# A dynamic convolution with batch norm: the last stage written out unit by unit, with more of it read during the last sample

## The edit

Three units and the first halves of two more (16.8 MB) are read during the last sample: half of unit 0 into the pooling slots of `arena`, units 1 and 2 into `ahead`, then the other half of unit 0 into `x_tile`, and halves of units 3 and 4 into the slots of `head` and `rest` that the last tile but one has left. The last stage has no loops any more. The first half of unit 0 is written in two parts, and the outputs of the last two units have places of their own in `ahead`. The last sample's statistics are aggregated in two steps, and scale and shift are computed by unit instead of by channel. At the start, the sums of sample 0 are written out without a loop, the small inputs are issued from ScalarE's queue between them, and 16 instead of 12 warm-up matmuls run. Cut to its core:

```diff
-    WARM = 12
+    WARM = 16
...
-        norm_tile = arena[:, :, :].rearrange("p (s k) (w r c f) -> p s f r (k w) c", s=RING_OUT, r=2, f=2, c=X)
-        flat_tile = arena[:, :, :].rearrange("p (s k) x -> p s (k x)", s=RING_OUT)
+        out_half = [arena[:, 2 * i:2 * i + 2, :].rearrange("p s x -> p (s x)") for i in range(2)]
...
+        early_half = {(0, 0): arena[:, 2:4, :].rearrange("p s x -> p (s x)"), (0, 1): flat_x[:, 0:UNIT // 2]}
+        for unit, tensor in ((3, head), (4, rest)):
+            for half in range(2):
+                early_half[unit, half] = tensor[:, half, :, :].rearrange("p w c -> p (w c)").bitcast(F32)[:, 0:UNIT // 2]
...
+        def steps_until(n):
+
+            return sum(6 if m == 0 else 4 for m in range(n))
+
+        def writes_until(half, n):
+
+            return sum(2 if m == 0 and half == 0 else 1 for m in range(n))
...
-            sp.dma_start(k_raw[:, :, :, :], kernels.rearrange("k o i u v -> (k o) i u v")).then_inc(kernels_loaded, 16)
...
+            def raw_of(n, pieces):
+
+                b, u = n // UNITS, n % UNITS
+                i = b // (B // 2)
+                src = raws[i][b - i * B // 2, QUAD * G * u:QUAD * G * (u + 1), 0:TILES * STRETCH]
+                return src.rearrange("(c q) (t h x) -> c h t q x", c=QUAD, t=TILES, h=pieces)
+
+            def read(n, only=None):
+                slot = (n - 1) % RING_IN
+                src = raw_of(n, 1)
+                for c in range(QUAD) if only is None else [only]:
+                    dst = read_tile[slot][c:P:QUAD, :].rearrange("p (q x) -> p q x", q=G)
+                    sp.dma_start(dst, src[c, 0, :, :, :]).then_inc(read_loaded[slot], 16)
+
+            def read_half(n, half, only=None):
+                src = raw_of(n, HALVES)
+                for c in range(QUAD) if only is None else [only]:
+                    dst = early_half[n, half][c:P:QUAD, :].rearrange("p (q x) -> p q x", q=G)
+                    sp.dma_start(dst, src[c, half, :, :, :]).then_inc(half_loaded[n, half], 16)
...
+            def last_sample(b):
+
+
+                early = [(0, 0, c) for c in range(QUAD)] + [(n, None, c) for n in (1, 2) for c in range(QUAD)]
+                for t in range(TILES):
+                    tile(b, t, t % 2, [])
+                    if t == 2:
+                        sp.wait_ge(pool_summed, CI * B)
+                        sp.wait_ge(w_sum_chain, W_SUM_STEPS * B)
+                        for i in range(2):
+                            sp.wait_ge(raw_written[i], 16 * TILES // 2)
+                    if 2 <= t < 2 + len(early):
+                        n, half, c = early[t - 2]
+                        if half is None:
+                            read(n, c)
+                        else:
+                            read_half(n, half, c)
...
-            for s in range(2):
-                sp.wait_ge(raw_written[s], 16 * TILES // 2)
-            for s in range(RING_IN):
-                if s == 1:
-                    sp.wait_ge(w_sum_chain, W_SUM_STEPS * B)
-                if s == 2:
-                    sp.wait_ge(pair_done, PAIRS * B * TILES)
-                read(0, s, s, 0)
...
+            sp.wait_ge(rest_ready, B * TILES)
+            read_half(0, 1)
+            sp.wait_ge(pair_done, PAIRS * (B * TILES - 1))
+            read_half(3, 0)
+            read_half(4, 0)
+            sp.wait_ge(pair_done, PAIRS * B * TILES)
+            read_half(3, 1)
+            read_half(4, 1)
+            for i in range(2):
+                sp.wait_ge(raw_written[i], 16 * B * TILES // 2)
+            for n in range(1 + RING_IN, ALL_UNITS - 1):
+                sp.wait_ge(normalised, steps_until(n - RING_IN + 1))
+                read(n)
+
+            n = ALL_UNITS - 1
+            sp.wait_ge(normalised, steps_until(n - RING_IN + 1))
+            src = raw_of(n, HALVES)
+            for half in range(HALVES):
+                signal = last_half_loaded if half else read_loaded[(n - 1) % RING_IN]
                 for c in range(QUAD):
+                    dst = read_tile[(n - 1) % RING_IN][c:P:QUAD, :].rearrange("p (q h x) -> p h q x", q=G, h=HALVES)
+                    sp.dma_start(dst[:, half, :, :], src[c, half, :, :, :]).then_inc(signal, 16)
+            for half in range(HALVES):
+                sp.wait_ge(out_written[half], 16 * writes_until(half, ALL_UNITS - 2))
+            sp.wait_ge(tail_written, 16 * TAIL_WRITES)
...
-            with act.Fori(0, CI // 4 - 1) as u:
-                for s in range(4):
-                    act.wait_ge(first_loaded[s], 16 * u + 16)
-                    sum_channel(4 * u + s, s)
-            for s in range(4):
-                act.wait_ge(first_loaded[s], 4 * CI)
-                if s < 3:
-                    sum_channel(CI - 4 + s, s)
+
+            params = [(watt[:, :, :], w_att), (batt[:, :], b_att), (gam[:, :], gamma), (bet[:, :], beta)]
+            for c in range(CI):
+                act.wait_ge(first_loaded[c % 4], 16 * (c // 4) + 16)
+                if c < CI - 1:
+                    sum_channel(c, c % 4)
+                if c == 0:
+                    act.dma_start(k_raw[:, :, :, :], kernels.rearrange("k o i u v -> (k o) i u v")).then_inc(kernels_loaded, 16)
+                if 4 <= c < 4 + len(params):
+                    to, of = params[c - 4]
+                    act.dma_start(to, of.partition_broadcast(P)).then_inc(params_loaded, 16)
...
+            for n in range(ALL_UNITS):
+                b, u = n // UNITS, n % UNITS
+                slot = (n - 1) % RING_IN
+                tail = n - (ALL_UNITS - 2)
                 for half in range(HALVES):
+                    if (n, half) in early_half:
+                        act.wait_ge(half_loaded[n, half], 16 * QUAD)
+                        source = planes(early_half[n, half], WIN // 2)
+                    else:
+                        if half == 0:
+                            rounds = sum(1 for m in range(1, n + 1) if (m - 1) % RING_IN == slot and (m, 0) not in early_half)
+                            act.wait_ge(read_loaded[slot], 16 * QUAD * rounds)
+                        elif n == ALL_UNITS - 1:
+                            act.wait_ge(last_half_loaded, 16 * QUAD)
+                        rows = slice(WIN // 2 * half, WIN // 2 * (half + 1))
+                        source = planes(read_tile[slot], WIN)[:, :, :, rows, :]
+                    if tail >= 0:
+                        act.wait_ge(normalised, steps_until(n))
+                        to = ahead[:, tail, UNIT // 2 * half:UNIT // 2 * (half + 1)]
+                    else:
+                        to = out_half[half]
+                        if n > 0:
+                            act.wait_ge(out_written[half], 16 * writes_until(half, n))
+                        elif half == 1:
+                            act.wait_ge(normalised, done)
+                    parts = 2 if tail == 1 or (n == 0 and half == 0) else 1
+                    dst = out[b, QUAD * u:QUAD * (u + 1), :, :].rearrange("c (t h k r) x -> h k t c (r x)", t=TILES, h=HALVES, k=parts)
+                    rows = WIN // 2 // parts
+                    for k in range(parts):
                         for f in range(2):
+                            nc.scalar.activation(natural(to)[:, f, :, rows * k:rows * (k + 1), :],
+                                                 source[:, f, :, rows * k:rows * (k + 1), :], ACT.Relu,
+                                                 bias=unit_shift[:, u:u + 1], scale=unit_scale[:, u:u + 1]).then_inc(normalised, 1)
+                            done += 1
+                        act.wait_ge(normalised, done)
+                        act.dma_start(dst[half, k, :, :, :], to[:, UNIT // 2 // parts * k:UNIT // 2 // parts * (k + 1)]).then_inc(
+                            tail_written if tail >= 0 else out_written[half], 16)
...
+            pair_stats(B * TILES - 1, TILES - 1, 0, 1)
+            aggregate(B - 1, 0, CHUNKS - 2, PAIRS * TILES * B - 1)
+            pair_stats(B * TILES - 1, TILES - 1, 1, 1)
+            aggregate(B, CHUNKS - 2, CHUNKS, PAIRS * TILES * B)
...
+            nc.vector.tensor_scalar(spread[:, 1, :], unit_of[:, :], total[:, 0:1], None, ALU.mult).then_inc(dev_ready, 1)
             dve.wait_ge(meansum_ready, 1)
-            link(nc.vector.tensor_copy(own[:, 0:1], ps[:, 0, 0:1]))
-            link(nc.vector.tensor_tensor(own[:, 1:2], total[:, 0:1], own[:, 0:1], ALU.subtract))
-            link(nc.vector.tensor_tensor(own[:, 2:3], own[:, 1:2], own[:, 1:2], ALU.mult))
-            link(nc.vector.tensor_tensor(own[:, 3:4], own[:, 2:3], total[:, 1:2], ALU.add))
-
-
-            quarter = same_channel[:, :, 0]
-            link(nc.vector.tensor_scalar(by_channel[:, 3, :], quarter, own[:, 3:4], None, ALU.mult))
-            nc.vector.tensor_scalar(by_channel[:, 4, :], quarter, total[:, 0:1], None, ALU.mult).then_inc(dev_ready, 1)
+            link(nc.vector.tensor_tensor(own[:, 0:1], total[:, 0:1], ps[:, 0, 0:1], ALU.subtract))
```

(175 more changed lines are left out.)

4 lines of the change are left out of this document (removed).

## What the kernel has to compute

```python
pooled = x.mean(axis=(2, 3))
att = jax.nn.softmax(pooled @ w_att.T + b_att, axis=1)
k_comb = jnp.einsum('bk,koiuv->boiuv', att, kernels)

def conv_one(xi, wi):
    return lax.conv_general_dilated(xi[None], wi, window_strides=(1, 1), padding='SAME', dimension_numbers=('NCHW', 'OIHW', 'NCHW'))[0]
out = jax.vmap(conv_one)(x, k_comb)
mean = out.mean(axis=(0, 2, 3))
var = out.var(axis=(0, 2, 3))
scale = (gamma * lax.rsqrt(var + EPS))[None, :, None, None]
out = (out - mean[None, :, None, None]) * scale + beta[None, :, None, None]
return jnp.maximum(out, 0.0)
```

## Baseline

| what | before |
|---|---|
| time, median of 3 runs | 4216.43 us |
| the profiled execution's own time, and its span | 4216.23 us, 4214.4 us |
| TensorE busy | 2879.9 us (68%) |
| VectorE busy | 2387.5 us (57%) |
| ScalarE busy | 2719.5 us (65%) |
| HBM read, written | 838.06 MB, 536.87 MB |
| chain that ended last | PE 68%, DMA 15%, ACT 5% |

### Profiler output for the unedited kernel

How to read it: one execution, slowest core, us unless ns; L and a number is a source line. 1 busy time by engine, 2 the same in 40 slices (tenths; PEclk the granted TensorE clock), 3 DMA queues, 4 the chain that set the end, 5 groups by cost and what they waited for, 6 DMA issues and landing times.

```text
span 4214.4 us, 45197 instructions
## 1 busy us (share of the span) xinstructions
PE 2879.9 (68%) x12346; PEld 2321.1 (55%) x12346; DVE 2387.5 (57%) x2233; ACT 2719.5 (65%) x1829; POOL 4.5 (0%) x14
## 2 busy tenths in 40 slices
PE   1999999999999999999999999999100000000000
PEld 1888888888878888888888888888100000000000
DVE  1787878888888787888878878888200000000000
ACT  7777777777777777777777776555444444444444
POOL 0000000000000000000000000000000000000000
PEclk9999999999999999999999999999655555555555
DMA  9988888898898888889888887656999999999999
GB/s 366 310 291 298 287 295 294 275 310 290 285 301 290 297 284 298 293 276 308 292 293 292 290 297 237 208 194 222 404 429 428 428 428 428 428 428 428 429 428 404
DMA packets 319180, 1376.50 MB, mean 327 GB/s; under 512 B 55985, under 2 KB 56241, under 8 KB 204721
## 3 DMA queue, kind: packets, MB, share of 16 engines
q1 hardware_dynamic: 262992, 839.21, 57.8%
q10 hardware_dynamic: 56160, 537.00, 31.8%
HBM read 838.06 MB, written 536.87 MB: 326 GB/s over the span
## 4 chain that ended last, share of the span: by engine, by line
PE 68%; DMA 15%; ACT 5%; another core or an unknown queue 5%; issue 3%; SPq 2%; ACTq 1%; DVE 0%; DVEq 0%
PE ps L835 68%; DMA out_dram<-arena 9%; ACT arena L545 5%; DMA ahead<-raw_conv 2%; DMA head<-raw_conv 2%; SPq L301 2%; DMA arena<-in_x_dram 2%; ACTq L508 1%; PE ps L801 0%; ACT arena L523 0%; DVE sample_mv L671 0%; ACT head L403 0%; ACT head L422 0%; ACT arena L386 0%
## 5 line engine op out<-in xcount | busy, mean ns | idle before, releaser
L835 PE MATMUL ps<-head,w_head 128*128 128x512 f32 x4080 | 1116.1, 395 | 0.2
L835 PE MATMUL ps<-rest,w_head 128*128 128x512 f32 x4080 | 1115.9, 395 | 0.0
L835 PE MATMUL ps<-head,w_rest 128*128 128x512 f32 x4080 | 1115.3, 395 | 0.0
L638 DVE TENSOR_TENSOR rest<-x_tile,head 128x2560 fp32r<-128x2560 f32 x256 | 723.5, 2826 | 455.3 <-ACT head L403 454.0
L428 ACT ACTIVATE arena<-ps 128x1024 f32<-128x1024 f32 x512 | 520.9, 1017 | 562.6 <-PE ps L835 561.8
L835 PEld LDWEIGHTS ps<-head,w_head 128*128 128x128 f32 x4080 | 766.8, 188 | 185.1 <-issue 3.0
L835 PEld LDWEIGHTS ps<-rest,w_head 128*128 128x128 f32 x4080 | 765.5, 188 | 186.4 <-DVE rest L652 4.4
L835 PEld LDWEIGHTS ps<-head,w_rest 128*128 128x128 f32 x4080 | 767.0, 188 | 183.3
L403 ACT ACTIVATE head<-x_tile 128x2560 fp32r<-128x2560 f32 x256 | 644.7, 2518 | 180.7 <-ACT arena L428 174.0
L657 DVE BATCH_NORM_STATS2 stats<-arena 128x512 f32 (+1 forms) x1024 | 633.0, 681 | 14.4 <-ACT arena L428 6.6
L422 ACT ACTIVATE head<-head 64x2072 fp32r<-64x2072 f32 x256 | 496.6, 1940 | 8.1
(11 more groups left out here) (82 smaller groups left out, 166.8 us busy)
## 6 DMA issues: line engine op xcount, KB each, us to landing
arena<-in_x_dram SPq DMA_DIRECT2D x256, 1024.0 KB, 7.8
raw_conv<-arena ACTq DMA_DIRECT2D x256, 1024.0 KB, 6.2
x_tile<-in_x_dram SPq DMA_DIRECT2D x2040, 128.0 KB, 2.6
out_dram<-arena ACTq DMA_DIRECT2D x126, 2048.0 KB, 12.0
ahead<-raw_conv SPq DMA_DIRECT2D x128, 1024.0 KB, 46.5
head<-raw_conv SPq DMA_DIRECT2D x64, 1024.0 KB, 47.7
rest<-raw_conv SPq DMA_DIRECT2D x60, 1024.0 KB, 46.3
x_tile<-in_x_dram SPq DMA_DIRECT2D x512, 64.0 KB, 2.8
```

The costliest lines, as they stand in the source:

```text
L638: nc.vector.tensor_tensor(split_view(rest, slot), x_view(slot), split_view(head, slot).bitcast(F32), ALU.subtract).then_inc(rest_ready, 1)
L835: last = nc.tensor.matmul(ps[:, 4 * slot + bank, :], w[:, s, :], part[:, slot, 2 * bank:2 * bank + 2, at:at + X], start=(i == 0 and s == 0 ...
```

## Timing with the edit

About level: a run takes 0.35% less time than it did.

| | median (lowest to highest) | runs | ratio to the kernel before, 95% interval |
|---|---|---|---|
| kernel before | 4215.66 us (4213.29 to 4217.74) | 7 | |
| changed kernel | 4200.76 us (4199.00 to 4204.76) | 7 | 0.9965 [0.9954, 0.9976] |

The kernel became 14.9 us faster by the medians.

A forecast was written before the change was run, and what follows sets the result against it. The prediction took the kernel after the last convolution as bound by DMA at 428 GB/s; -19.6 + 5 - 2 - 1, about -18, and 1 us less for the unknown, gave 4199 us, range 4191 to 4209.

The forecast's parts named there:

- Bytes read early: Last stage: 8.39 MB more read ahead while TensorE still works, 19.6 us less at 428 GB/s.
- TensorE does not wait for the extra reads: Last sample: one extra 1 MB piece per tile, as earlier samples carry for pooling, was expected not to make TensorE wait.
- The way to the other side: Early reads delay x tiles (about 11 us each) and unrolled instructions stall DMA queues: about 4230 us; slower given 0.05.
- DMA runs short after the first outputs: Near 2980 us reads run out; the next waits for unit 1, writes alone leave DMA idle: about 5 us charged.
- Shorter statistics: Before the last stage: aggregation mostly ahead of the last copy, first normalisation 5 to 6 us earlier, alone freeing nothing.
- DMA was busy then: Around the first normalisation at 2982.9 us: DMA already busy, so starting it earlier alone frees nothing.
- The start: First matmul group from 5.54 towards 3.89 us by longer warm-up; sums of sample 0 wait for DMA anyway: 1 us gained.
- The end: Last 17.4 us ran at 291 GB/s, 5.6 us lost; own places for the last outputs give 2 us back.

## Afterwards

### Why the prediction was right, and where its terms missed

The main cause of the result is that the last stage had 5.9 MB less to move when the convolutions ended. For 1100 us and more that stage moves 428 GB/s with the DMA engines fully busy, in both kernels, so 5.9 MB fewer are 14 us. Shown by moving the early reads alone: with all of them issued after the last tile, and the rest of the change kept, DMA moved 14.0 MB less in the 369 us before the last matmul and the kernel took 4231.69 us, 30.9 us more than the changed kernel's 4200.76 us; with the pieces of tiles 2 to 13 issued in one block 33 us before the end, 4.8 MB less were moved early and it took 4209.27 us, 8.5 us more. That second kernel read only 1.1 MB more ahead than the kernel before, 2.6 us, and was still 6.4 us faster than it, so some 4 us of the 14.9 us have other sources; its profile shows an earlier end of the convolutions (by 4.4 us) and no pause of DMA behind it. The prediction gave the main cause, and 4200.76 us lie in its range (4191 to 4209 us; forecast 4199 us). Not all of its terms were right:

- **Bytes read early, forecast -19.6 us.** The mechanism was right, the size was not: about 14 us. The prediction took 8.39 MB as additionally read by the end of the convolutions, but the traces show 5.9 MB. The second half of unit 0 and the first halves of units 3 and 4 (6.3 MB; a unit is 4 channels of the raw result, 4.19 MB) are issued only when their buffers come free, 5 to 15 us before the end of the last matmul, and DMA moved only 202 and 279 GB/s from 2950 to 2960 us, with the write of a raw tile among it. Of these 6.3 MB about 3.8 MB arrived in time, an estimate from the 8.4 MB of the kernel before plus 5.9 MB, less the 10.5 MB issued beside tiles 2 to 13. The rest was read behind the convolutions. What was short was room to read into, not DMA: from 2800 to 2900 us, with no early read under way, DMA moved 200 GB/s, from 2940 to 2945 us nothing, and SyncE waited 17.4 us for `x_tile` to come free before it issued the second half of unit 0.
- **TensorE does not wait for the extra reads.** Right: in a stretch with early reads DMA moved 287 instead of 201 GB/s and TensorE was busy for 100.00 of 100 us. The way to the other side that the prediction named, x tiles delayed by the early reads and queues stalled by the written-out instructions, did not show: the x tiles of the last sample landed in 2.7 us at the median (2.6 before), and the long stretch of the written-out stage ran at 428 GB/s like the looped one.
- **DMA runs short after the first outputs, forecast +5 us.** The step was that the next read must wait for unit 1 to be normalised and that writes alone leave DMA idle until then. Right in size: 400 instead of 431 GB/s in the 60 us that begin 21 us after the last matmul, 4.3 us. With the pieces of tiles 2 to 13 issued in one block the dip was gone (429 GB/s). In the changed kernel the next read is issued at 3000.66 us, just after unit 1 is normalised, as forecast. The shortage came some 10 us later than the 2980 us of the prediction, and DMA did not stand idle: its slowest 5 us, from 3000 to 3005 us, moved 277 GB/s.
- **Shorter statistics, forecast 5 to 6 us earlier, without a gain of its own.** The shift was ready 6.5 us sooner after the last matmul (7.4 instead of 13.9 us), but the first normalisation only 4.0 us sooner (9.9 us), since it then waited for the last raw tile to be written. By the clock of the profile it began 7.1 us earlier, at 2975.76 us, and 3.1 us of these are the earlier end of the convolutions. DMA was full in the 21 us behind the last matmul, at 419 GB/s. In the kernel before it was not, at 366 GB/s with 93 GB/s around the last matmul, so the prediction's "DMA was busy then" was too simple: filling this pause was worth 2.6 us, for which it had no term. What a longer chain would cost in the changed kernel was not tried.
- **The start, forecast -1 us for a longer warm-up: probably mis-sized.** In the profiles the last matmul ended 3.1 us earlier, and putting the start back cost 2.7 us by medians, with overlapping intervals; profiles with the same new start differ by 3.6 us at the last matmul, so the size is not settled. The first group of matmuls did go from 5.54 to 4.00 us, with a granted clock of 0.68 and 1.00 in the stretch. The prediction took the sums of sample 0 as waiting for DMA anyway. They did, but DMA came earlier, as the input is now issued ahead of the convolution kernels and the small parameters: the first channel arrived at 5.55 instead of 8.57 us, and at 8.73 us with the start put back. What the warm-up and the order of the issues are each worth was not tried apart.
- **The end, forecast -2 us from places of their own for the last two units' outputs: wrong in sign in the profiles.** In the last 64.4 us DMA ran at 362 instead of 389 GB/s, which costs 4.1 us. ScalarE waited 11.03 us for the last half unit to arrive, DMA fell from 427 to 265 and then 10 GB/s in three stretches of 5 us, and then two computations and writes followed one another. Taking the own places of the last outputs away left it at 362 GB/s and the time at 4202.13 us, no difference that the runs resolve, so the step that gave the places a value failed, and they are not the cause of the loss either. Why this stretch runs at 362, 362, 362 and 383 GB/s in four of the six profiles taken and at 389 in the other two (one of them with own places) is open.

That the sum still came out 1.8 us from the median is partly luck. In the profiles the bytes gave 6 us less than forecast and the end cost 6 us more than forecast; against that, the filled pause at the last matmul gave 2.6 us and the start, as far as the profiles show it, 2 us more. The profiled execution was also 4.0 us longer than the median; whether the others lost as much at the end is not known.

### What to carry to other kernels

Where a stage runs at the full speed of DMA, as this one does at 428 GB/s, its time follows the bytes that are left when it begins, and a read that fits into a stage bound by another engine gains about its size divided by that speed. Count what has really arrived by then from the windows of the trace, not what was issued: reads that wait for a buffer freed at the very end count only in part (here about 3.8 of 6.3 MB). When the reads are done early and the next one has to wait for a buffer, DMA can run short soon after the change of stage (here 4.3 us); look there, and at the last read of the ring, for what is given back.

### What the runs showed of the hardware

One straggling read can hold up a stage that is otherwise full: with DMA at 427 GB/s from 4138 to 4185 us, the last six pieces that the last stage reads (0.5 MB each) took 34.4 us at the median (25.9 to 42.1 us) from issue to landing. The last one landed at 4192.52 us; in the 2 us before 4192 us DMA moved 25 GB/s, and nothing from there until the next write was issued at 4195.05 us. The Trainium skill's page "DMA: Bandwidth & Descriptors" ("Issuing engines are not separate DMA queues") says that transfers started by different engines run on the same 16 DMA engines and interleave; the trace fits that, since reads and writes here share 428 GB/s and a read issued at 4150.42 us landed at 4192.52 us among the writes.

The first group of matmuls ran at a mean granted clock of 0.68 of full speed, so partly at the lower level of 1.2 GHz, after a warm-up of 24 passes (5.26 us) and 1.9 us of standing still, and at 1.00 after a warm-up of 32 passes (6.44 us) and 1.4 us. In the kernel whose pieces for tiles 2 to 13 were issued in one block, a pause of 2.5 us after 32 passes (5.28 us) also left it at 1.00 and the group at 4.00 us, so here it was not the length of the pause that decided. The group took 5.54 and 5.55 us in the two profiles with 24 passes, 3.99 to 4.00 us in the four with 32.

Where the sums of sample 0 ran in a loop, ScalarE loaded its function table again in every pass, seven times from 8.57 to 70.53 us at 1.28 us each; written out, it loaded it once, at 0.74 us.
